# Layernorm tiles of a transformer layer: loads and statistics by halves, and the norms moved to earlier steps

**Profiler page.** The page is one execution under the profiler, slowest core; times in us unless marked ns, Lnnn a source line. Parts: engine busy times, 40 slices in busy tenths (PEclk is TensorE's granted clock), DMA queues, the critical chain, the costliest instruction groups (busy, mean ns, idle before and its releaser), DMA issues.

```text
span 1461.9 us, 26076 instructions; the slowest of 8 cores (1454.4 to 1461.9 us)
## 1 busy us (share of the span) xinstructions
PE 1394.6 (95%) x8442; PEld 731.7 (50%) x8600; DVE 620.9 (42%) x1555; ACT 524.2 (36%) x896; POOL 51.5 (4%) x66
## 2 busy tenths in 40 slices
PE   3868999999999999999999999999999999999997
PEld 2544555555555555555555554554444444444443
DVE  4566333333333332333333333324444437666664
ACT  3344544344335335344343442451221212222222
POOL 1000000000000000000000001101000000000000
PEclk9889999999999999999999999999999999999999
DMA  9766444144144143232341445759932253333332
GB/s 185 202 165 145 67 59 62 19 66 59 23 66 49 32 59 46 42 59 35 48 65 19 62 62 77 113 113 171 188 105 87 81 98 94 89 102 110 92 101 87
DMA packets 188322, 124.50 MB, mean 85 GB/s; under 512 B 123680, under 2 KB 173472, under 8 KB 186272
## 3 DMA queue, kind: packets, MB, share of 16 engines
q1 hardware_dynamic: 135488, 79.79, 23.4%
q0 software_dynamic: 52704, 43.03, 21.0%
HBM read 119.67 MB, written 16.78 MB: 93 GB/s over the span
## 4 chain that ended last, share of the span: by engine, by line
PE 91%; DMA 3%; issue 2%; DVE 1%; ACT 1%; SPq 1%; DVEq 0%; ACTq 0%; POOLq 0%
PE PS L550 41%; PE PS L683 15%; PE PS L782 15%; PE PS L669 8%; PE PS L650 8%; PE PS L558 2%; DMA R<-x 1%; DMA R<-R 1%; PE PS L793 1%; PE PS L805 1%; DMA R<-wqkv 1%; DVE sst L840 1%; ACT R L1123 0%; ACT R L1108 0%; SPq L333 0%
## 5 line engine op out<-in xcount | busy, mean ns | idle before, releaser
L550 PE MATMUL PS<-R 128*128 128x512 bf16 x2774 | 698.6, 379 | 4.4 <-issue 0.2
L1123 ACT ACTIVATE R<-PS,cbuf 128x512 bf16<-128x512 f32 (+3 forms) x640 | 383.6, 622 | 515.3 <-PE PS L650 510.7
L550 PEld LDWEIGHTS PS<-R 128*128 128x128 bf16 x2880 | 271.1, 98 | 271.4 <-issue 0.8
L782 PE MATMUL PS<-R 128*128 128x512 bf16 x998 | 226.5, 379 | 1.1
L683 PE MATMUL PS<-R 128*128 128x512 bf16 x1002 | 221.8, 379 | 1.9 <-DVE R L884 0.7
L650 PE MATMUL PS<-R 128*128 128x384 bf16 (+2 forms) x639 | 202.4, 348 | 3.3 <-ACT R L1123 2.4
L669 PE MATMUL PS<-R 128*128 128x129 bf16 x2176 | 166.1, 221 | 14.2 <-DVE R L904 9.2
L669 PEld LDWEIGHTS PS<-R 128*128 128x128 bf16 x2176 | 142.3, 98 | 70.7 <-issue 19.1
L683 PEld LDWEIGHTS PS<-R 128*128 128x128 bf16 x1024 | 99.8, 98 | 119.8 <-issue 1.4
L782 PEld LDWEIGHTS PS<-R 128*128 128x128 bf16 x1024 | 98.9, 98 | 115.1
L892 DVE TENSOR_TENSOR R<-R,cbuf 128x128 bf16<-128x128 bf16 x256 | 56.6, 222 | 198.3 <-ACT R L1123 195.0
(11 more groups left out here) (62 smaller groups left out, 536.3 us busy)
## 6 DMA issues: line engine op xcount, KB each, us to landing
R<-wqkv POOLq DMA_DIRECT2D x31, 768.0 KB, 12.2
R<-x SPq DMA_DIRECT2D x16, 1024.0 KB, 7.7
R<-x SPq DMA_DIRECT2D x32, 512.0 KB, 4.8
out<-R SPq DMA_DIRECT2D x15, 1024.0 KB, 3.9
R<-w_out POOLq DMA_DIRECT2D x16, 512.0 KB, 12.3
R<-weightT POOLq DMA_DIRECT2D x8, 1024.0 KB, 39.0
R<-R SPq DMA_TRANSPOSE x152, 3.1
out<-R SPq DMA_DIRECT2D x4, 256.0 KB, 2.6
```

The source lines that it names most:

```text
L550: ins = e.matmul(to, wbf[:, w:w + 128], R1[:, x:x + 512], start=(c == 0), stop=(c == 15))
L782: e.matmul(to, x2T[t % 2][:, 128 * c:128 * c + 128], wT[:, 2048 * c + 512 * f:2048 * c + 512 * f + 512], start=(c == 0), stop=False)
L1123: e.activation(slot(x)[:, o:512], bank(score_bank(x))[:, o:512], AF.Exp, bias=EBIAS, scale=1.0).then_inc(exp_done)
```

**Old kernel.**

| what | before |
|---|---|
| time, median of 3 runs | 1461.61 us (1461.52 to 1461.71) |
| the profiled execution's own time | 1463.47 us |
| its span, slowest core (core 6) | 1461.9 us |
| spans of the 8 cores | 1454.4 to 1461.9 us |
| TensorE (PE) busy | 1394.6 us, 95% |
| VectorE (DVE) busy | 620.9 us, 42% |
| ScalarE (ACT) busy | 524.2 us, 36% |
| PE busy in 0 to 225 us | 176.14 us |

**Task.**

```python
h = layernorm(x)                                   # over the 2048 features of a token
qkv = h @ w_qkv                                    # 16 heads of 128
q, k, v = split(qkv); q = q / sqrt(128)
attn = softmax(where(causal, q @ k.T, -1e10))      # by head
x = x + layernorm((attn @ v) @ w_out)
h = layernorm(x)
base = h @ weight.T
w = top2_softmax(h @ router_w.T)                   # 8 experts, 2 kept, renormalised
x = x + layernorm(base + sum_e w[e] * ((h @ A[e].T) @ B[e]) * 2)
```

**Modification.** A tile of x is loaded by two DMAs of 1024 features each, with a semaphore for each half. VectorE takes the statistics of a half at a time, in two calls, and the first half of the next tile stands between a tile's aggregation and its norm; on ScalarE the root moves likewise (in the stretch before unit 0 between the two copies of a tile, later to the step of the second half). SyncE loads tiles 4 and 5 before the transpose of unit 0's V instead of after it, and the other loads and token transposes move accordingly. The steps at which tiles 4 to 9 are measured, normed and transposed move ahead. The first projection waits for all four tiles and goes over 512 tokens at once.

```diff
--- before.py
+++ after.py
@@ -70,16 +70,16 @@
 STEPS_UNIT = 12
 STEPS_LAST = 12
 
-
-LN_STEPS = {(2, 1): (5, 0), (2, 2): (5, 1), (2, 4): (6, 0), (2, 5): (6, 1),
-            (2, 7): (7, 0), (2, 8): (7, 1)}
-
-X_STATS = {(1, 8): 4, (2, 0): 5, (2, 2): 6, (2, 4): 7, (2, 7): 8,
-           (3, 0): 9, (3, 3): 10, (3, 6): 11, (4, 0): 12, (4, 3): 13,
-           (5, 0): 14, (5, 3): 15}
-X_NORM = {(1, 10): 4, (2, 1): 5, (2, 3): 6, (2, 6): 7, (2, 8): 8,
-          (3, 2): 9, (3, 5): 10, (3, 8): 11, (4, 2): 12, (4, 5): 13,
-          (5, 2): 14, (5, 5): 15}
+LN_STEPS = {(1, 10): (4, 0), (1, 11): (4, 1), (2, 0): (5, 0), (2, 1): (5, 1),
+            (2, 3): (6, 0), (2, 4): (6, 1), (2, 6): (7, 0), (2, 7): (7, 1)}
+
+
+X_FIRST = {(1, 4): 4, (1, 7): 5, (1, 10): 6, (2, 1): 7, (2, 5): 8, (2, 8): 9,
+           (3, 0): 10, (3, 2): 11, (4, 0): 12, (4, 2): 13, (5, 0): 14, (5, 3): 15}
+X_NORM = {(1, 7): 4, (1, 10): 5, (2, 1): 6, (2, 4): 7, (2, 8): 8, (2, 11): 9,
+          (3, 2): 10, (3, 5): 11, (4, 2): 12, (4, 5): 13, (5, 2): 14, (5, 5): 15}
+X_SECOND = {(1, 5): 4, (1, 8): 5, (1, 11): 6, (2, 2): 7, (2, 6): 8, (2, 9): 9,
+            (3, 1): 10, (3, 3): 11, (4, 1): 12, (4, 3): 13, (5, 1): 14, (5, 4): 15}
 
 
 def done_at(i, k):
@@ -213,7 +213,9 @@
 
 
         ld_const = sem("ld_const")
-        ld_x = [sem("ld_x%d" % s) for s in range(4)]
+
+        ld_x = [[sem("ld_xa%d" % s) for s in range(4)],
+                [sem("ld_xb%d" % s) for s in range(4)]]
 
         ld_w = [[sem("ld_wa0"), sem("ld_wa1")], [sem("ld_wb0"), sem("ld_wb1")]]
         ld_w1 = sem("ld_w1")
@@ -322,9 +324,11 @@
                     e.wait_ge(xn_done[0], t - 3)
                     e.wait_ge(xn_done[1], t - 3)
 
-                e.dma_start(out=xstage[t % 4],
-                            in_=x_in[128 * t:128 * t + 128, :],
-                            max_dma_last_dim=2048).then_inc(ld_x[t % 4], 16)
+                for f in range(2):
+                    e.dma_start(out=xstage[t % 4][:, 1024 * f:1024 * f + 1024],
+                                in_=x_in[128 * t:128 * t + 128,
+                                         1024 * f:1024 * f + 1024],
+                                max_dma_last_dim=2048).then_inc(ld_x[f][t % 4], 16)
 
             def turn_tokens(t):
                 b, o = t // 4, 128 * (t % 4)
@@ -391,22 +395,27 @@
             e.dma_start(out=cbuf[:], in_=consts_t.ap()).then_inc(ld_const, 16)
             for t in range(4):
                 load_x(t)
+
+            e.wait_ge(ld_w1, 16)
+            load_x(4)
+            load_x(5)
             turn_v(0)
-
-            e.wait_ge(ld_w1, 16)
-            for t in range(4, 9):
+            for t in range(6, 10):
                 load_x(t)
             turn_v(1)
             turn_att(0)
-            for t in range(9, 12):
-                load_x(t)
+            load_x(10)
+            load_x(11)
             turn_tokens(8)
             load_x(12)
+            turn_tokens(9)
+            load_x(13)
             turn_v(2)
             turn_att(1)
-            for t in range(9, 12):
-                turn_tokens(t)
-                load_x(t + 4)
+            turn_tokens(10)
+            load_x(14)
+            turn_tokens(11)
+            load_x(15)
             turn_v(3)
             turn_att(2)
             turn_tokens(12)
@@ -450,7 +459,7 @@
                 p = h % 2
                 if h == 0:
 
-                    e.wait_ge(ld_x[2], 16)
+                    e.wait_ge(ld_x[0][2], 16)
                 if h >= 2:
                     e.wait_ge(qkv_done, 3 * (AT[(h - 2, 3)] + 1))
                 for hh in range(2):
@@ -552,28 +561,21 @@
                 if k % 4 == 3:
                     ins.then_inc(qkv_done)
 
-            def part(to, m, c, x, n, o=0, first=True):
-
+            def part(to, m, c, x, n, o=0):
 
                 return e.matmul(to[:, o:o + n], wbf[:, 384 * c + 128 * m:
                                                     384 * c + 128 * m + 128],
                                 R1[:, x + 512 * c + o:x + 512 * c + o + n],
-                                start=(c == 0 and first), stop=(c == 15))
+                                start=(c == 0), stop=(c == 15))
 
             def project_first():
 
 
-                e.wait_ge(xt_copied, 6)
+                e.wait_ge(xt_copied, 7)
                 e.wait_ge(ld_w[0][0], 16)
                 for m in range(3):
                     for c in range(8):
-                        part(bank(qkv_bank(m)), m, c, 0, 384)
-                token_transposes(6)
-                token_transposes(7)
-                e.wait_ge(xt_copied, 7)
-                for m in range(3):
-                    for c in range(8):
-                        part(bank(qkv_bank(m)), m, c, 0, 128, 384, False)
+                        part(bank(qkv_bank(m)), m, c, 0, 512)
                 e.wait_ge(xt_copied, 8)
                 e.wait_ge(ld_w[1][0], 16)
                 for m in range(3):
@@ -688,7 +690,7 @@
                                 start=(c == 0), stop=(c == 15))
 
             e.wait_ge(ld_const, 16)
-            for g in range(6):
+            for g in range(8):
                 token_transposes(g)
             project_first()
             for i in range(1, NU + 1):
@@ -701,9 +703,6 @@
                             score(i - 1, j)
                         for n, u in av_at(i, k):
                             attend(n, u)
-                        if k == 0:
-                            token_transposes(8)
-                            token_transposes(9)
                         project_third(k)
                         if (i, k) in LN_STEPS:
                             t, f = LN_STEPS[i, k]
@@ -728,6 +727,9 @@
                         score(i - 1, j)
                     for n, u in av_at(i, k):
                         attend(n, u)
+                    if (i, k) in LN_STEPS:
+                        t, f = LN_STEPS[i, k]
+                        token_transposes(2 * t + f)
 
 
             e.wait_ge(exp_done, SC0[NU])
@@ -834,9 +836,15 @@
 
 
         def dve_program(e):
-            def x_statistics(t):
-                e.wait_ge(ld_x[t % 4], 16 * (t // 4 + 1))
-                for f in range(4):
+            def x_first(t):
+                e.wait_ge(ld_x[0][t % 4], 16 * (t // 4 + 1))
+                for f in range(2):
+                    e.bn_stats(bn(t % 2, f),
+                               xstage[t % 4][:, 512 * f:512 * f + 512])
+
+            def x_second(t):
+                e.wait_ge(ld_x[1][t % 4], 16 * (t // 4 + 1))
+                for f in range(2, 4):
                     ins = e.bn_stats(bn(t % 2, f),
                                      xstage[t % 4][:, 512 * f:512 * f + 512])
                 ins.then_inc(x_stats)
@@ -907,9 +915,13 @@
 
             e.memset(Vaug.rearrange("p (k f) -> p k f", f=VW)[:, :, 128:129], 1.0
                      ).then_inc(ones_set)
-            for t in range(4):
-                x_statistics(t)
-                x_norm(t)
+            x_first(0)
+            x_second(0)
+            for t in range(1, 4):
+                x_first(t)
+                x_norm(t - 1)
+                x_second(t)
+            x_norm(3)
             for i in range(NU + 1):
                 for k in range(steps(i)):
                     if i >= 1 and k >= 1:
@@ -921,10 +933,12 @@
                         copy_projection(i, done_at(i, k))
                     for n, u in av_at(i, k):
                         norm_att(n, u)
-                    if (i, k) in X_STATS:
-                        x_statistics(X_STATS[i, k])
+                    if (i, k) in X_FIRST:
+                        x_first(X_FIRST[i, k])
                     if (i, k) in X_NORM:
                         x_norm(X_NORM[i, k])
+                    if (i, k) in X_SECOND:
+                        x_second(X_SECOND[i, k])
             norm_att(NU - 1, 3)
 
             def o_statistics(t):
@@ -1126,20 +1140,20 @@
             e.wait_ge(ld_const, 16)
 
             e.activation(small_one, EPSC, AF.Ln, bias=EPSC, scale=1.0)
+            x_root(0)
             for t in range(4):
-                x_root(t)
                 copy_tokens(2 * t)
+                if t < 3:
+                    x_root(t + 1)
                 copy_tokens(2 * t + 1)
             for i in range(NU + 1):
                 for k in range(steps(i)):
                     for j in scores_at(i, k):
                         exponential(i - 1, j)
-                    if (i, k) == (2, 0):
-                        copy_tokens(8)
-                        copy_tokens(9)
                     if (i, k) in X_NORM:
-                        x_root(X_NORM[i, k])
                         x_half(X_NORM[i, k])
+                    if (i, k) in X_SECOND:
+                        x_root(X_SECOND[i, k])
                     if (i, k) in LN_STEPS:
                         t, f = LN_STEPS[i, k]
                         copy_tokens(2 * t + f)
```

**Predicted.** TensorE was taken to bound the kernel, with its waits before about 150 us to shrink: 3.5, 4, 9 and 3 us sum to 19.5, less a quarter for new waits, giving 1447 us, range 1440 to 1456.

**Outcome.** Run time stayed within half a per cent, down by 0.41%.

The change is faster: 1455.96 us in the median of 6 runs (1454.62 to 1458.56) against 1461.82 us of before, ratio 0.9959 with a 95% interval of 0.9946 to 0.9971. That is 5.9 us off where 14.6 were forecast. The ratios of this document compare executions in which no die ran at a lower granted clock; where one did (0.81 to 0.96 of full speed), the time was 3 to 19% longer.

What follows compares the result with a forecast made beforehand.

Steps and rivals of the forecast that it cites:

- The first stage: Before unit 0: fourth tile some 3.5 us earlier, projection no longer in two column pieces; 3.5 us off the path.
- the gap at the root: First stage, VectorE: 0.79 us idle per tile for the root, to be filled by half a tile's statistics, about 1.2 us.
- an earlier start: First stage, VectorE: the first statistics can start on half a load; no size of its own given.
- Unit 1: Loading tile 4 before V's transpose ends VectorE's stand until 52.96 us and should return about 4 us.
- Units 2 to 4: Tiles 4 and 5 normed a unit earlier take away 9 us of copy and DMA waits; clock about 3 us more.
- the waits for copies: Units 2 to 4: 5 of TensorE's 6.3 us waiting for copied token transposes should go.
- the transposing DMA: Units 2 to 4: TensorE's whole 4.1 us wait for a transposing DMA should go.
- The clock term of 3 us: Less TensorE idling should keep the granted clock up (0.65 in one 10 us window), about 3 us.
- The way to the other side: Tile 4 lands no earlier, work behind its statistics comes late, token transposes collide with loads: 1466 us; slower overall had 0.03.
- A quarter of the sum: Left for new waits: VectorE meeting tile 4 at step 4 of unit 1, V's transpose queueing behind two loads.
- the sum of 19.5 us: All savings together, 3.5, 4, 9 and 3 us, before a quarter is left to new waits.

**Why the prediction was wrong in size and right in direction.**

The cause of the 5.9 us gained: token tiles 4 to 11, which the later units need, are taken up earlier (tiles 10 and 11, which the section on the change does not name, by three steps). With everything before unit 0 put back as it was, the ratio to before is 0.9956, against 0.9959 for the whole change, so all of the gain lies in these tiles. With the loads of tiles 4 and 5 put back behind V's transpose alone, the ratio rises to 0.9978, 2.8 us. With tiles 8 to 11 alone put back to their old steps it rises to 0.9982, 3.4 us. Each figure is known to a microsecond or two only, as the intervals (about 0.0012 to each side) allow. That they add up to about the whole 6.0 us of the ratio is not shown to be more than chance: the two were not put back together, and the steps of tiles 4 to 7 and the halving of the later tiles were not tried by themselves.

The time lies at the upper edge of the stated range, 1440 to 1456 us, because the range was wide; the sum behind it is wrong in the following terms.

- **The first stage was forecast at 3.5 us off the path and brought none; this is the step that failed outright.** Alone on the kernel before it measured 1.0013 (1.0001 to 1.0024), and the change without it 0.9956. The forecast took two savings from VectorE's rows, the gap at the root and an earlier start, and left out what the stage waits for.
  - The half loads do not land in half the time. On the profiled core the first half of tile 1 lands at 13.1 us. The weights, which wait for the third tile, are issued at 16.7 us in the median of the cores when they wait for half of it, at 16.2 before, when they waited for all of it (16.6 to 17.7 in the other executions with halves, 16.8 in the other one with whole tiles). The statistics of tile 1's first half stand in order before tile 0's norm, which so moves from 12.44 to 13.45 us in the median, and tile 3's norm gains 2.0 us instead of 3.5.
  - The Trainium skill, page "DMA: Bandwidth & Descriptors", section "Two DMAs through the same engine are not ordered", says that nothing orders DMAs across the 16 engines. No run here shows a load overtaking another: the second, third and fifth half loads, which an engine waited for, landed in that order, at 9.9, 13.1 and 17.5 us on the profiled core. What the trace shows is that the fifth of eight half loads, issued at 3.87 us, landed at 17.5 us, and the third of four whole loads, issued at 2.56 us, at 15.6 us on the profiled core of before, though only two and a half tiles are asked for up to the one and three up to the other. Why the half loads land so late was not looked into.
  - The projection now starts after all four tiles, at 29.74 us instead of 27.34, which gives the rest away. Putting the projection back into two pieces, with all else as in the change, does not help: on four of the eight cores the early piece then waits 2.9 to 5.0 us for the first weights, which the change does not bring forward, and unit 1 begins at 43.8 to 44.9 us. On the other four, without that wait, it begins at 40.9 to 41.7, at most 1.0 us ahead of the median before.
- **Unit 1 was forecast at 4 us and gave 1.6** (from its start to that of unit 2, 20.2 us before and 18.6 after). The mechanism was right: tile 4's statistics start 5.5 us earlier (52.16 to 46.70), and the waits for scaled outputs in unit 1 fall from 4.9 to 3.3 us in the median of the cores. With V's transpose first again VectorE stood 5.67 us for the load, and TensorE then 8.1 us for a scaled output. But the new order brings waits of its own: on five of the eight cores 0.7 to 4.4 us for V's transpose behind two loads, and on all of them waits, of 3.0 us at the longest, for outputs whose scaling stands behind the statistics of tile 5.
- **Units 2 to 4 were forecast at 12 us (5 of the waits for copies, 4 of the transposing DMA and 3 of clock) and gave 6.4**, 1.1 of them in unit 2, 3.5 in unit 3 and 1.8 in unit 4.
  - The waits for copies, where 5 of 6.3 us were to go, fell by 2.1. Unit 2 still waits for ScalarE's copies, 2.1 us at the start, because a root that waits for VectorE stands in order before a copy whose data are ready. With the copy put first, in the two steps that have both, the ratio is 0.9934, 3.6 us better than the change, and unit 2 takes 22.8 us instead of 26.4.
  - The 4.1 us for the transposing DMA, which was to go whole, became 3.0 on the slowest cores, and in the median of the eight it stayed at 2.8. Tile 11's transpose is issued 7.4 us earlier (100.7 instead of 108.1), but unit 4, which waits for it, begins 6.6 us earlier too.
  - The 3.5 us of unit 3 come with a wait that the forecast did not name. Before, TensorE stood 3.0 us in unit 3 for masks and 0.9 for a scaled output on the slowest core, which VectorE does behind the statistics of later tiles. After the change both are gone.
  - The clock term of 3 us came in small part only. The mean granted clock of the cores from 40 to 130 us went from 0.88 to 0.90 only, and from 80 to 90 us it is 0.66, between the two levels (1.2 and 2.4 GHz are 0.5 and 1.0). With ScalarE's copies first it is 0.94 from 40 to 130 us.
- The way to the other side, tile 4 landing no earlier, did not come about. A quarter of the sum, 4.9 us, had been left for new waits; the sum of 19.5 us came to 8.4 at the end of unit 4 and 5.9 in the time. The 8.4 are of one execution of each kernel, whose own times differ by 6.8 us; the one of before was 1.7 us slower than the median.

**What to carry to other kernels.**

Splitting a load bought nothing here, because the half that mattered landed no earlier: look for what lands last, and see whether the change moves it, before counting gaps of the engine behind it. In an engine that runs in order, an operation that waits costs everything ready behind it, so put ready work ahead of a wait that another engine has yet to meet; two such swaps together were worth about 3.6 us here, more than half of what the whole change gained. One profiled execution is not the time: with the first stage alone unit 4 ended 3.2 us earlier in it, and the times of all the executions showed no gain. A step moved ahead pays only where what it needs moves with it: the earlier statistics without the earlier load made unit 1 longer than before.

**What was not expected of the hardware.**

A wait of PE can cost more than its length. Behind waits of 1.78 and 2.10 us within five microseconds the next 16 matmuls of 128 x 128 took 1.91 us on the profiled core, against 1.06 us for the same group on the profiled core where the second wait was taken away (1.91 us on six of eight cores with the wait, 1.06 on five of eight without).

A transposing DMA of a token tile (128 x 2048 bf16) took 8.4 us from its issue until PE went on, 4.82 of them in the issue itself, where the median of all transposing DMAs of the kernel, most of them a quarter as large, is 3.2 us from issue to landing.
